# A Mamba block with modulation: time steps computed through PSUM, halo sums on GpSimd, B and C projected a slot later, output taken from its banks before it is scaled

### What does this kernel compute?

```python
def mamba2(xn, in_proj_w, conv_w, conv_b, A_log, D_param, dt_bias, mnorm_w, out_proj_w):
    xz = xn @ in_proj_w.T
    z, xBC, dt_proj = ...
    xc = silu(causal_depthwise_conv(xBC, conv_w) + conv_b)
    x_conv, B_proj, C_proj = ...
    dt = softplus(dt_proj + dt_bias)
    A = -exp(A_log)
    # over the tokens t of each sequence, for each head:
    #   h = exp(A * dt_t) * h + dt_t * x_t (outer) B_t
    #   y_t = h . C_t + D * x_t
    y = rmsnorm(y * silu(z), mnorm_w)
    return y @ out_proj_w.T
```

### Which lines change?

It does five things.

- The chain that computes a block's time steps keeps four of its six arrays in the bank `misc` (PSUM); each operation of the chain on VectorE has one operand there. The chain is two operations longer.
- The halo sums of the convolution (the taps that reach into the block before) are computed by GpSimd for all channels at once, at the start of slot 0 of a sequence's second block; the bias is put in as well. The first three columns of a tile are then written from the projection's bank and the halo, where before the halo was added in SBUF.
- The transposed decays are made at the end of slot 7. The projection of B and C, their convolution and Silu move from slot 7 to slot 0, and scores, their copy and the transposed B from slot 0 to slot 1.
- In the slot that ends a block, ScalarE first copies the two output banks to SBUF unscaled and scales them there later.
- TensorE's output matmuls of that slot (`accumulate`) then stand ahead of the matmuls of the states, as in other slots.

```diff
...
-        u_t = hs[:, :, 0 * HEADS:1 * HEADS]
-        a_t = hs[:, :, 1 * HEADS:2 * HEADS]
-        e_t = hs[:, :, 2 * HEADS:3 * HEADS]
-        l_t = hs[:, :, 3 * HEADS:4 * HEADS]
-        m_t = hs[:, :, 4 * HEADS:5 * HEADS]
+        a_t = hs[:, :, 0 * HEADS:1 * HEADS]
+        l_t = hs[:, :, 1 * HEADS:2 * HEADS]
         dt_s = sb("dt_s", [P, 2, NC, HEADS])
...
         misc = pb("misc")
+        u_p, e_p, m_p, d_p = (misc[:, n * NC * HEADS:(n + 1) * NC * HEADS].rearrange("p (c h) -> p c h", c=NC) for n in range(4))
         inj = pb("inj")
...
                     if at.st == 0:
-                        sp.wait_ge(s["bc_ready"], 2 * at.i + 2)
-                        sp.dma_start(cc[0:NS, at.q, :], cc[NS:P, at.q, :]).then_inc(s["c_moved"], 16)
                         wait_apart(sp, s["dat_taken"], 6 * at.i + 6)
...
                                      ).then_inc(s["p_loaded"], 16)
+                if at.st == 0 and exists(b, j, 0):
+                    sp.wait_ge(s["bc_ready"], 2 * at.i + 2)
+                    sp.dma_start(cc[0:NS, at.q, :], cc[NS:P, at.q, :]).then_inc(s["c_moved"], 16)
                 if at.st == 4 and exists(b, j, at.st - SPI):
...
+            def halos(batch):
+                base = 8 * batch
+                def weights(tap, n):
+                    return cw[:, :, tap:tap + 1].broadcast_to([P, YT + 1, n])
+                pool.wait_ge(s["halo_set"], base + 2)
+                pool.tensor_tensor(halo[:, :, :], tail[:, :, :], weights(0, 3), ALU.mult).then_inc(s["halo_set"], 1)
+                pool.tensor_tensor(halo_t[:, :, 0:2], tail[:, :, 1:3], weights(1, 2), ALU.mult).then_inc(s["halo_set"], 1)
+                pool.tensor_tensor(halo_t[:, :, 2:3], tail[:, :, 2:3], weights(2, 1), ALU.mult).then_inc(s["halo_set"], 1)
+                pool.wait_ge(s["halo_set"], base + 5)
+                pool.tensor_tensor(halo[:, :, 0:2], halo[:, :, 0:2], halo_t[:, :, 0:2], ALU.add).then_inc(s["halo_set"], 1)
+                pool.wait_ge(s["halo_set"], base + 6)
+                pool.tensor_tensor(halo[:, :, 0:1], halo[:, :, 0:1], halo_t[:, :, 2:3], ALU.add).then_inc(s["halo_set"], 1)
+                pool.wait_ge(s["halo_set"], base + 7)
+                pool.tensor_tensor(halo[:, :, :], halo[:, :, :], cb[:, :].unsqueeze(2).broadcast_to([P, YT + 1, TAPS - 1]),
+                                   ALU.add).then_inc(s["halo_set"], 1)
             def slot(b, j):
                 at = At(b, j)
                 k = at.k
                 nxt = exists(b, j, at.st - SPI)
-                mid, old, out = exists(b, j, 1), exists(b, j, 2), exists(b, j, 3)
+                new, mid, old, out = (exists(b, j, n) for n in range(4))
                 m, o, u = At(b, j - 1), At(b, j - 2), At(b, j - 3)
...
+                if new and at.st == 0 and at.q:
+                    halos(at.b + j // SPB)
                 if nxt and at.st == 2:
...
             def decay_exp(i):
-                act.wait_ge(s["dtc"], 8 * i + 8)
+                act.wait_ge(s["dtc"], 9 * i + 9)
                 act.activation(a_t[:, :, :], a_t[:, :, :], ACT.Exp).then_inc(s["da_exp"], 1)
             def softplus_parts(i):
                 act.wait_ge(s["a_done"], i + 1)
-                act.activation(e_t[:, :, :], a_t[:, :, :], ACT.Exp, scale=-1.0).then_inc(s["e_done"], 1)
+                act.activation(e_p, a_t[:, :, :], ACT.Exp, scale=-1.0).then_inc(s["e_done"], 1)
                 act.wait_ge(s["e_done"], i + 1)
-                act.activation(l_t[:, :, :], e_t[:, :, :], ACT.Ln, bias=1.0).then_inc(s["l_done"], 1)
+                act.activation(l_t[:, :, :], e_p, ACT.Ln, bias=1.0).then_inc(s["l_done"], 1)
             softplus_parts(0)
-            start_bc(0)
             decay_exp(0)
-            finish_bc(0, 0)
...
                         act.activation(sq[:, t, :], yb[:, u.ring, t, :], ACT.Square).then_inc(s["sq_done"], 1)
+                if ends_block(b, j):
+                    if new:
+                        act.wait_ge(s["decay_stored"], 32 * at.i + 32)
+                    act.wait_ge(s["o_ready"], SPI * at.i)
+                    act.wait_ge(s["o_stored"], 16 * at.i)
+                    for n in range(2):
+                        act.activation(o_acc[:, 2 * n:2 * n + 2, :].rearrange("p c n -> p (c n)"), oa[n][:, :], ACT.Copy
+                                       ).then_inc(s["o_taken"], 2)
                 def start_conv(t):
...
                 if nxt and at.st == 7:
-                    start_bc(at.i + 1)
-                if ends_block(b, j):
-                    if new:
-                        act.wait_ge(s["decay_stored"], 32 * at.i + 32)
-                    act.wait_ge(s["o_ready"], SPI * at.i)
-                    act.wait_ge(s["ry_done"], at.i)
-                    act.wait_ge(s["o_stored"], 16 * at.i)
-                    for c in range(NC):
-                        act.activation(o_acc[:, c, :], oa[c // 2][:, (c % 2) * HID:(c % 2 + 1) * HID], ACT.Copy,
-                                       scale=r_y[:, c:c + 1]).then_inc(s["o_taken"], 1)
+                    decay_exp(at.i + 1)
+                if new and at.st == 0:
+                    start_bc(at.i)
                 if new:
...
                     squares(at.i + 1)
-                if nxt and at.st == 7:
-                    decay_exp(at.i + 1)
-                    finish_bc(at.i + 1, (at.q + 1) % IPB)
+                if new and at.st == 0:
+                    finish_bc(at.i, at.q)
+                if ends_block(b, j):
+                    act.wait_ge(s["ry_done"], at.i)
+                    act.wait_ge(s["o_taken"], 4 * at.i)
+                    for c in range(NC):
+                        act.activation(o_acc[:, c, :], o_acc[:, c, :], ACT.Copy, scale=r_y[:, c:c + 1]
+                                       ).then_inc(s["o_scaled"], 1)
...
-            def halos(first, count, signal, base):
-                tiles = slice(first, first + count)
-                def weights(tap, n):
-                    return cw[:, tiles, tap:tap + 1].broadcast_to([P, count, n])
-                dve.wait_ge(signal, base + 1)
-                dve.tensor_tensor(halo[:, tiles, :], tail[:, tiles, :], weights(0, 3), ALU.mult).then_inc(signal, 1)
-                dve.tensor_tensor(halo_t[:, tiles, 0:2], tail[:, tiles, 1:3], weights(1, 2), ALU.mult).then_inc(signal, 1)
-                dve.tensor_tensor(halo_t[:, tiles, 2:3], tail[:, tiles, 2:3], weights(2, 1), ALU.mult).then_inc(signal, 1)
-                dve.wait_ge(signal, base + 4)
-                dve.tensor_tensor(halo[:, tiles, 0:2], halo[:, tiles, 0:2], halo_t[:, tiles, 0:2], ALU.add).then_inc(signal, 1)
-                dve.wait_ge(signal, base + 5)
-                dve.tensor_tensor(halo[:, tiles, 0:1], halo[:, tiles, 0:1], halo_t[:, tiles, 2:3], ALU.add).then_inc(signal, 1)
-            def conv_pair(tiles, init, init0, step, step0, q, signal, halo_count, last):
+            def conv_start(ch, dst, bank, step, q, halo_count):
+                if q == 0:
+                    dve.tensor_copy(tail[:, ch, :], bank[:, T - TAPS + 1:T]).then_inc(step, 1)
+                else:
+                    dve.wait_ge(s["halo_set"], halo_count)
+                    dve.scalar_tensor_tensor(dst[:, 0:TAPS - 1], bank[:, 0:TAPS - 1], cw[:, ch, TAPS - 1:TAPS], halo[:, ch, :],
+                                             ALU.mult, ALU.add).then_inc(step, 1)
+            def conv_pair(tiles, init, init0, step, step0, q, halo_count, last):
                 for n, (ch, rows, dst, bank) in enumerate(tiles):
                     dve.wait_ge(init, init0 + n + 1)
-                    if q == 0:
-                        ins = dve.tensor_copy(tail[0:rows, ch, :], bank[0:rows, T - TAPS + 1:T])
-                        ins.then_inc(step, 1)
-                    else:
-                        if n == 0:
-                            dve.wait_ge(signal, halo_count)
-                        dve.tensor_tensor(dst[:, 0:TAPS - 1], dst[:, 0:TAPS - 1], halo[0:rows, ch, :], ALU.add
-                                          ).then_inc(step, 1)
+                    conv_start(ch, dst, bank, step, q, halo_count)
                 for k in range(TAPS - 1):
...
                     dve.wait_ge(step, step0 + 2)
-                    dve.sem_inc(signal, 1)
+                    dve.sem_inc(s["halo_set"], 1)
             def conv_bc(i, q, batch):
-                if q:
-                    halos(YT, 1, s["halo_bc"], 6 * batch)
                 dve.wait_ge(s["bc_init"], i + 1)
-                if q == 0:
-                    dve.tensor_copy(tail[:, YT, :], misc[:, T - TAPS + 1:T]).then_inc(s["bc_step"], 1)
-                else:
-                    dve.wait_ge(s["halo_bc"], 6 * batch + 6)
-                    dve.tensor_tensor(bc[:, 0:TAPS - 1], bc[:, 0:TAPS - 1], halo[:, YT, :], ALU.add).then_inc(s["bc_step"], 1)
+                conv_start(YT, bc, misc, s["bc_step"], q, 8 * batch + 8)
                 for k in range(TAPS - 1):
                     off = TAPS - 1 - k
```

(85 more changed lines are left out.)

### What does the profiler show before the change?

The page is one execution under the profiler, slowest core; times in us unless marked ns, Lnnn a source line. Parts: engine busy times, 40 slices in busy tenths (PEclk is TensorE's granted clock), DMA queues, the critical chain, the costliest instruction groups (busy, mean ns, idle before and its releaser), DMA issues. The chain is left out here.

```text
span 1673.9 us, 30795 instructions
## 1 busy us (share of the span) xinstructions
PE 1422.4 (85%) x10236; PEld 1146.1 (68%) x10236; DVE 1262.5 (75%) x2402; ACT 818.7 (49%) x2054; POOL 956.1 (57%) x677
## 2 busy tenths in 40 slices
PE   1689888989896898989888989887998499999994
PEld 0567666767675677767666767766777388888884
DVE  5688897889789878878887899789887255555553
ACT  4546545555564555546545555654545333333330
POOL 4167567847774786577467757864767313323212
PEclk7689899999997999999899999998999699999997
DMA  7233222322332233223232423322332501111110
GB/s 229 82 101 102 73 92 88 117 81 89 116 108 70 89 103 100 83 89 116 76 101 76 127 70 101 114 89 70 92 99 64 183 26 51 57 50 56 50 32 26
DMA packets 82780, 148.10 MB, mean 88 GB/s; under 512 B 9400, under 2 KB 47032, under 8 KB 82624
## 3 DMA queue, kind: packets, MB, share of 16 engines
q1 hardware_dynamic: 82624, 146.17, 27.8%
HBM read 131.44 MB, written 13.66 MB: 87 GB/s over the span
## 5 line engine op out<-in xcount | busy, mean ns | idle before, releaser
L352 POOL TENSOR_TENSOR dec<-dec,g_s 128x512 f32<-128x512 f32 x256 | 323.1, 1284 | 362.3 <-DVE w_end L729 362.0
L854 PE MATMUL pj<-h_hi,w_hi 128*128 128x512 f32 x512 | 238.8, 466 | 99.1 <-DVE xc L635 99.0
L498 ACT ACTIVATE xw<-xdt,w_end 128x64 f32<-128x64 f32 x1024 | 257.7, 335 | 119.6 <-DVE w_end L729 112.6
L726 DVE TENSOR_TENSOR_SCAN dec<-a_bc,inj 128x512 f32<-128x512 f32 x256 | 297.6, 1203 | 20.5 <-issue 7.4
L635 DVE SCALAR_TENSOR_TENSOR xc<-pj,cw,xc 128x509 f32<-128x509 f32 (+2 forms) x384 | 257.2, 737 | 0.0
L996 PE MATMUL oa<-w_o,yb 128*128 128x256 f32 x1024 | 232.4, 380 | 0.0
L854 PE MATMUL pj<-h_lo,w_hi 128*128 128x512 f32 x512 | 217.8, 425 | 0.0
L854 PE MATMUL pj<-h_hi,w_lo 128*128 128x512 f32 x512 | 217.3, 424 | 0.0
L996 PEld LDWEIGHTS oa<-w_o,yb 128*128 128x128 f32 x1024 | 193.6, 190 | 28.6 <-issue 0.2
L854 PEld LDWEIGHTS pj<-h_hi,w_hi 128*128 128x128 f32 x512 | 107.2, 209 | 132.4 <-DVE xc L635 114.8
L367 POOL TENSOR_TENSOR yb<-yb,xc 128x512 f32<-128x512 f32 x128 | 164.1, 1282 | 32.3 <-DVE xc L736 32.2
(11 more groups left out here) (190 smaller groups left out, 2696.6 us busy)
## 6 DMA issues: line engine op xcount, KB each, us to landing
a_bc<-decay_scratch SPq DMA_DIRECT2D x128, 512.0 KB, 3.7
p_bc<-product_scratch SPq DMA_DIRECT2D x128, 256.0 KB, 3.9
dec<-w_in SPq DMA_DIRECT2D x17, 256.0 KB, 4.0
xt<-x SPq DMA_DIRECT2D x8, 512.0 KB, 4.7
h_scratch<-xt SPq DMA_DIRECT2D x8, 512.0 KB, 5.1
o_scratch<-o_acc SPq DMA_DIRECT2D x8, 512.0 KB, 5.6
x<-o_scratch SPq DMA_DIRECT2D x8, 512.0 KB, 3.9
hb<-h_scratch SPq DMA_DIRECT2D x8, 512.0 KB, 4.8
```

Of the source, the lines that this page charges most:

```text
L352: pool.tensor_tensor(d, d, g_s[:, m.q, :], ALU.mult).then_inc(s["m_done"], 1)
L498: last = act.activation(xw[:, c, h * HD:(h + 1) * HD], xdt[:, m.buf, c, h * HD:(h + 1) * HD], ACT.Copy, scale=w_end[:, m.buf, c, h:h + 1])
L726: dve.tensor_tensor_scan(dec[:, m.buf, h, :], a_bc[:, h, :], inj[:, :], 0.0, ALU.mult, ALU.add).then_inc(s["scan_done"], 1)
L854: last = pe.matmul(bank[:, :], w[:, kk, cols], h[:, q, kk, :], start=first, stop=(kk == KH - 1 and w is w_lo))
```

### What were the times without the change?

| | value |
|---|---|
| median of three runs | 1676.47 us |
| profiled execution, its own time | 1675.66 us |
| its span on the core | 1673.9 us |
| mean granted clock of TensorE | 0.928 |
| TensorE matmul busy | 1422.4 us (85%) |
| VectorE busy | 1262.5 us (75%) |
| GpSimd busy | 956.1 us (57%) |
| ScalarE busy | 818.7 us (49%) |
| slot lengths around one block, from one copy of `p_end` to the next (us) | slot 7 to 0: 29.0; then 15.6, 17.4, 16.4, slot 3 to 4: 20.3, then 18.6, 16.3, 19.1 |
| multiply of tokens by time steps, read from PSUM (L743), mean of 126 | 683 ns |
| move of C between partitions (DMA), issue to landing | 2.4 us |
| scores on TensorE (L965), four chunks | 1.16 us |
| copy of the scores from PSUM (L782) | 0.68 us |

### Did it help?

Change in run time: -6.1%.

The kernel after takes 1574.81 us (median of four runs, 1570.67 to 1576.80) beside 1676.37 before (median of four runs): 101.6 us less, ratio 0.939, 95% interval 0.9364 to 0.9415. The forecast was 1604.

A forecast was written before the change was run, and what follows sets the result against it. TensorE and VectorE were taken to bound the blocks together. Terms of -49, -18, -20, -20 and +28 summed to -79 us, taken as -72 for new waits: likeliest 1604 us, range 1580 to 1642.

The forecast's parts named there:

- The chain of time steps: Last slot of a block: with a PSUM operand 9.4 us becomes about 4, B/C convolution leaves; 7 us per transition, -49.
- TensorE's order: Slot that ends a block: output matmuls ahead of the state matmuls fill a 3.2 us wait; about -3 each, -20.
- The halo sums: Convolution's halo sums leave VectorE: 5 us in four blocks, -18.
- the other additions: Halo additions on VectorE, priced all together: now reading PSUM, they shrink from 0.65 us to 0.25, -20.
- B, C and scores later: Slots 0 to two: later B and C delay GpSimd's first decay product; +3 to +4 us per block, +28.
- The 7 us taken off for new waits: Whole kernel: some of the summed -79 us turns into other waits, so -72 was taken.
- The case for a slower kernel: GpSimd holds up PSUM operands too, late scores stall GpSimd, then TensorE, 5 us a block: about 1700 us; slower 0.05.

### Why the direction was right and the size was not

The forecast was 1604 us, with a range of 1580 to 1642; the kernel after took 1574.81. The main cause of the 101.6 us is that VectorE's short operations on SBUF no longer wait for GpSimd, on two paths that TensorE waits for: the chain of time steps now has an operand in PSUM, the halo sums are GpSimd's, and the halo additions read the projection's bank in PSUM. With the time steps' chain put back into SBUF alone the kernel took 1622.62 us, 47.8 more, and with the halo sums and additions put back on VectorE in SBUF 1622.78, 48.0 more. TensorE's order in slot 3, the slot that ends the block before, brought 35.7: with it put back the kernel took 1610.46. Against these stands the later place of B and C: with the three others undone the kernel took 24.4 us more than the one before. The sum of the parts, -107, is near what was measured; the forecast's own sum was -79. More than half of the difference of 28 is the term for TensorE's order.

- **The chain of time steps, forecast -49, measured 47.8: right.** The forecast said that operations of 0.29 us take 1.27 to 2.4 beside GpSimd, and that an operand in PSUM spares them this. With the chain in SBUF each operation that ran beside GpSimd ended some 0.1 us after one of its instructions (1.3 us, or 2.35 for the longest), and operations after GpSimd's last one took 0.29; with an operand in PSUM all took 0.28 to 0.30 us beside the same instructions, save the reciprocal, which takes 0.95 either way. One thing was read wrongly: the 2.4 us was one long GpSimd instruction, not two. The Trainium skill (SBUF — State Buffer, "SBUF: two separate sides") describes an exclusive lock that the loser waits for until the other's whole instruction is over; the traces agree, with ends of 634.60 us after 634.52 and 636.98 after 636.83. Its section "Who interferes with whom" says that a VectorE instruction with at most one SBUF input, outside its two-port modes, does not contend; here too the traces agree, with 0.28 to 0.30 us. That the number came out so near is in part luck: the forecast counted 5.4 us a transition for the chain and 2.3 for the convolution of B and C that leaves the slot, and took 7. The chain alone brought 6.4; with the chain in SBUF, the transition without that convolution was only 0.2 us shorter than before (192.2 beside 193.6 in seven).
- **TensorE's order, forecast -20, measured 35.7: too small, and the step that failed.** The forecast took the wait of 3.2 us ahead of the state matmuls, priced it by its length, 3 us a slot, and counted seven slots. With the order put back, eight slots became longer, 37.2 us in sum (124.6 to 161.8) or 4.7 each: slot 3 of the first block has the same order. What the forecast put at nothing is what comes behind a TensorE wait: the granted clock there was 0.50, that is 1.2 GHz, the state matmuls took 1.97 us instead of 1.09 and projections 0.63 instead of 0.39. With the wait filled by useless matmuls the clock stayed at 1.00, and six of the seven filled slots were 1.4 to 1.9 us shorter and the last 0.3, although TensorE did more in them. Whether the order gains as much without ScalarE's early copy of the banks was not run; that copy alone brought nothing (167.0 beside 167.9). The low clock had been read in the rows for slot 7, but it was left out of this term. That activity is what releases a clock which is throttled by default is what the Trainium skill says (TensorE: Matmul & The Clock Gate, "What's actually happening"); the filled wait agrees, at 1.00 against 0.50.
- **The halo sums, forecast -18, measured 25.5 with the two additions beside them; the other additions, forecast -20 for all, measured about 21.** The sums were priced by VectorE's time, 4.5 us a block. The stretch grew by 6.4 a block, because TensorE waited 5.0 to 6.3 us for the convolution behind them and then ran seven to twelve matmuls at the low clock, most of them 0.63 us long; the same step failed. The additions were about right, though their share is only what is left of the 48.0 and was not measured alone.
- **B, C and scores later, forecast +28, measured +24.4: right in size, only partly in place.** The forecast put most of it on GpSimd, whose first decay product waits for the scores. GpSimd did wait 7.5 us in slot 1 instead of 2.8, but the next stretch did not grow: it had that slack. The cost, 3.1 us for each of seven blocks, lies in VectorE's list from slot 0 to 1: the convolution of 2.3 us, and 1.1 of waiting for the scores, behind which its scans stand. Another 4.3 us, which no term of the forecast had, came at the start of the program, ahead of the first slots.
- **The 7 us taken off for new waits** may have been needed: undone one at a time the parts add up to 107, and together they brought 101.6. Whether the 5.5 us between are new waits was not shown.
- The case for a slower kernel, that operands in PSUM are held up too and the late scores cost 5 us a block, did not come about: those operations kept their 0.28 to 0.30 us, and the later place cost 3.1.

### What carries over to other kernels?

Where VectorE runs a chain of short operations beside a busy GpSimd, look at the mean of each against its fastest: a mean that matches the length of GpSimd's instructions points to a wait for them, and one operand in PSUM removed it here. Price a TensorE wait by its length and by the slow matmuls behind it, which the timeline shows; filling it with work that stands later in the list paid twice here. Count the slots that an edit reaches, not those that it was meant for. When parts of a change gain much, undo them together as well: a loss (here 24.4 us) can hide in the sum.

### What did the runs show of the hardware?

- In the chain between SBUF operands VectorE and GpSimd took turns: one VectorE operation for each GpSimd instruction, so that five dependent operations of 0.22 to 0.29 us took as long as five GpSimd instructions (7.6 us before, from 658.47 to 666.07). A small operation was no better off: adding three columns in SBUF took 770 ns on average in the run with the halos on VectorE, and 215 from PSUM.
- GpSimd's halo sums on 17 to 51 columns took 238 to 289 ns each.
- Behind TensorE's waits the granted clock often fell to 0.50. Of the twelve matmuls of a projection pair, seven ran at 0.56 to 0.80 us behind the wait of 3.2 us that is shown, and eleven or twelve behind waits of 8.1 to 8.2 us. The length of the wait did not decide it alone: in the kernel after, the waits of 1.9 to 2.0 us between slots 7 and 0 were followed by six slow matmuls in three transitions and by none in the first, where the clock stayed at 1.00.
